# Embedding gathers issued in bursts of four, each burst awaited before the next

## What was changed

After every fourth gather of a unit, and after its last one, GpSimd waits on the unit's semaphore until all gathers issued so far for it have landed. A tile's 8, 8 and 4 gathers are thus issued as five bursts of four. To know the value to wait for, `gather` takes the quarter as well.

```diff
+BURST = 4
...
-            def gather(t):
-                for s, f in enumerate(GATHERED):
-                    pool.indirect_dma_start(
-                        rows[:, t, s, :], None, tables[f],
-                        bass.IndirectOffsetOnAxis(ap=idx[:, t, f:f + 1], axis=0)).then_inc(gathered[t][s // T_UNIT], 16)
+            def gather(q, t):
+                for u, (first, n) in enumerate(T_UNITS):
+                    for s in range(first, first + n):
+                        f = GATHERED[s]
+                        pool.indirect_dma_start(
+                            rows[:, t, s, :], None, tables[f],
+                            bass.IndirectOffsetOnAxis(ap=idx[:, t, f:f + 1], axis=0)).then_inc(gathered[t][u], 16)
+                        done = s + 1 - first
+                        if done % BURST == 0 or done == n:
+                            pool.wait_ge(gathered[t][u], 16 * (n * q + done))
+                            settle(pool)
 
             for t in range(TILES):
                 pool.wait_ge(idx_loaded[t], 16)
-                gather(t)
+                gather(0, t)
             with pool.Fori(1, QUARTERS) as q:
                 for t in range(TILES):
                     pool.wait_ge(ring_filled, rows_read(q - 1, t))
                     pool.wait_ge(idx_loaded[t], 16 * (q + 1))
                     settle(pool)
-                    gather(t)
+                    gather(q, t)
```

## What the kernel has to compute

```python
e = jnp.stack([tbl_0[ids[:, 0]], ..., tbl_25[ids[:, 25]]], axis=1)   # (2048, 26, 128)
combined = jnp.concatenate([e, dense_x[:, None, :]], axis=1)         # (2048, 27, 128)
interact = jnp.einsum('bfd,bgd->bfg', combined, combined)
z = interact[:, _TRIU_I, _TRIU_J]                                    # 351 pairs
h = jnp.concatenate([z, r_dense_x], axis=1)
h = jnp.maximum(h @ W_top1 + b_top1, 0.0)                            # 479 -> 512
h = jnp.maximum(h @ W_top2 + b_top2, 0.0)                            # 512 -> 256
y = h @ W_top3                                                       # 256 -> 1
```

## The kernel as it stood

| what | value |
|---|---|
| time, median of 3 runs | 450.22 us (449.77 to 450.31) |
| span of the profiled execution (its own time) | 760.0 us |
| TensorE matmul busy | 441.6 us (58%), mean granted clock 0.811 |
| GpSimd busy | 307.2 us (40%), 320 gathers of 304.9 us |
| VectorE, ScalarE busy | 233.8 us, 204.7 us |
| DMA queue of the gathers | 10240 packets, 20.99 MB, 9.7% of 16 engines |
| chain that ended last | 45% an unknown queue, 36% TensorE |

### One profiled run, no edit

The page is one execution under the profiler, slowest core; times in us unless marked ns, Lnnn a source line. Parts: engine busy times, 40 slices in busy tenths (PEclk is TensorE's granted clock), DMA queues, the critical chain, the costliest instruction groups (busy, mean ns, idle before and its releaser), DMA issues.

```text
span 760.0 us, 6708 instructions
## 1 busy us (share of the span) xinstructions
PE 441.6 (58%) x2174; PEld 352.7 (46%) x2174; DVE 233.8 (31%) x333; ACT 204.7 (27%) x385; POOL 307.2 (40%) x329
## 2 busy tenths in 40 slices
PE   2521228707274936728191874818465592899797
PEld 1310015606153736627171753717343472788695
DVE  2401115302243725011061663203052471532420
ACT  3201015503211303313140211414140130454632
POOL 7777740365454170634527054361707236000000
PEclk9999999956575977959696695968878595899989
DMA  5731110011131011311121011310112001100210
GB/s 157 194 93 52 52 31 1 22 48 33 41 93 31 8 52 28 81 31 28 42 73 54 0 39 31 78 48 8 55 38 75 21 21 48 38 20 1 58 39 19
DMA packets 41220, 35.75 MB, mean 47 GB/s; under 512 B 31401, under 2 KB 34721, under 8 KB 41070
## 3 DMA queue, kind: packets, MB, share of 16 engines
q0 software_dynamic: 10240, 20.99, 9.7%
q1 hardware_dynamic: 28948, 14.37, 7.4%
q10 hardware_dynamic: 2016, 0.19, 0.2%
HBM read 29.77 MB, written 5.76 MB: 47 GB/s over the span
## 4 chain that ended last, share of the span: by engine, by line
another core or an unknown queue 45%; PE 36%; issue 7%; ACT 5%; DVE 4%; DMA 2%; SPq 1%; DVEq 0%; ACTq 0%
PE ring L440 14%; PE mlp L381 4%; PE table_out L381 3%; ACT ct L536 3%; PE mlp L382 3%; DVE one_hot L653 3%; PE table_out L382 3%; PE ring L410 3%; PE mlp L466 2%; PE mlp L475 1%; DMA z<-in_tbl 1%; DVE z L669 1%; PE mlp L468 1%; PE mlp L365 1%
## 5 line engine op out<-in xcount | busy, mean ns | idle before, releaser
L328 POOL DMA_INDIRECT rows<-in_tbl,idx x320 | 304.9, 953 | 335.8 <-DMA idx<-in_ids 241.9
L440 PE MATMUL ring<-ct 128*128 128x108 f32 x1024 | 163.5, 317 | 73.1 <-DVE z L669 67.1
L440 PEld LDWEIGHTS ring<-ct 128*128 128x128 f32 x1024 | 164.1, 234 | 89.6 <-DVE z L669 68.8
L579 ACT COPY z<-ring 27x216 f32<-27x216 f32 x64 | 33.3, 521 | 337.4 <-remote 218.0
L668 DVE COPY z<-ring 27x216 f32<-27x216 f32 x64 | 33.7, 527 | 271.7 <-remote 180.4
L381 PE MATMUL mlp<-one_hot,tab_hi 125*128 125x512 f32 x96 | 55.1, 573 | 98.7 <-DVE one_hot L653 71.9
L653 DVE TENSOR_SCALAR one_hot<-spread_ids,row_no 125x512 fp32r<-125x512 f32 x108 | 77.5, 747 | 112.3 <-remote 72.5
L381 PE MATMUL table_out<-one_hot,tab_hi 125*128 125x512 f32 x96 | 56.7, 590 | 60.8 <-issue 27.3
L410 PE MATMUL ring<-ident,rows 128*128 128x128 f32 x320 | 47.8, 297 | 55.5 <-DVE z L669 29.7
L381 PEld LDWEIGHTS mlp<-one_hot,tab_hi 125*128 125x128 f32 x96 | 22.0, 229 | 117.3 <-DVE one_hot L653 81.7
L653 DVE TENSOR_SCALAR one_hot<-mlp,row_no 125x512 fp32r<-125x512 f32 x72 | 51.0, 748 | 81.9 <-remote 66.2
(11 more groups left out here) (40 smaller groups left out, 249.8 us busy)
## 6 DMA issues: line engine op xcount, KB each, us to landing
z_dram<-z SPq DMA_DIRECT2D x32, 175.5 KB
rows<-in_tbl,idx POOLq DMA_INDIRECT x320
z<-in_tbl SPq DMA_DIRECT2D x6, 500.0 KB
pairs<-z_dram SPq DMA_DIRECT2D x16, 117.0 KB
dense_t<-in_dense_cols SPq DMA_DIRECT2D x1, 1024.0 KB
pairs<-z_dram SPq DMA_DIRECT2D x8, 104.0 KB
w_sb<-in_W_top SPq DMA_DIRECT2D x1, 702.0 KB
w_sb<-in_W_top SPq DMA_DIRECT2D x1, 512.0 KB
```

Of the source, the lines that this page charges most:

```text
L328: pool.indirect_dma_start(rows[:, t, s, :], None, tables[f], bass.IndirectOffsetOnAxis(ap=idx[:, t, f:f + 1], axis=0)).then_inc(gathered[t ...
L440: mm = pe.matmul(ring[r][:, i // 4, (i % 4) * n:(i % 4 + 1) * n], left, right, start=True, stop=True)
L579: act.copy(z_view(t, gu, 0), gram_view((UNITS * t + u) % 2, 0))
```

## A guess before measuring

GpSimd's gather issue was taken as the bound: first gather 3, gathers 400 or 304, waits 192, tail 40, giving 635 or 539 us. The middle, 590 us, was forecast, range 520 to 690.

## Measured

The edit cost 41.7% of the run time.

| | before | after |
|---|---|---|
| time, median of 3 runs | 450.22 us (449.77 to 450.31) | 638.53 us (634.46 to 638.54) |
| ratio | | 1.4166 (95%: 1.4106 to 1.4225) |
| profiled span | 760.0 us | 636.7 us |

The kernel is 188 us slower. The profiled span of after agrees with its time, so this trace can be read without the doubt that lay on the one before. First the page's busy times and slices, which answer to the table and slices of before (PE is TensorE's matmuls, PEld its weight loads, DVE VectorE, ACT ScalarE, POOL GpSimd). The work is the same, spread over more time, and GpSimd is busy for four or five tenths of nearly every slice until the end is near.

The account below looks back on a forecast made before the run.

Parts of the forecast that it names:

- The mechanism: On GpSimd, each of 80 added waits costs the landing of the burst's last gather, which nothing overlaps: 192 us in all.
- The size of a wait: On GpSimd, 2.4 us for each added wait, taken between bounds of 1.8 us and 3.7 us.
- unnamed waits: In the earlier profile, ScalarE and VectorE waited for something the trace doesn't name; 300 us, taken as mostly absent when timed.
- The upper bound, 3.7 us: Most a wait on GpSimd would cost: ScalarE and VectorE waited until about 3.7 us after a tile's last gather.
- The gap of 0.30 us between two gathers: On GpSimd, 0.30 us between gather instructions, perhaps the profiler's: 320 gathers take 400 us with it, 304 us without.
- The term "320 gathers": GpSimd's back-to-back issue of all gathers: 400 us at 1.25 us each, or 304 us if the gap is the profiler's.
- gathers had little slack before: Before the change, GpSimd's 400 us, the first gather's 3 us and the last tile's tail about fill the measured time.
- The tail of 40 us: From the last tile's transposes to the end, about 720 to 760 us in the profile, nothing can be gathered behind: 40 us.
- The way to a faster time: Unnamed waits are real in timed runs and short bursts break them up: about 430 us; chance of faster 0.06.

## Afterwards

### Why the prediction was right, and where its sum was off

The main cause of the measured outcome is that GpSimd, whose back-to-back issue of gathers already filled the time, now stands idle behind each of the 80 bursts until its own last gather has landed, on average 2.38 us beyond its usual pace. In the changed kernel the last gather starts at 594.2 us. In a kernel with the same waits, each for the burst before, it starts at 406.5 us. That is 188 us, all of the slowdown (638.53 - 450.22 = 188 us).

- **The mechanism, that nothing overlaps the landing and every wait adds to GpSimd's time: right.** Only the usual 1.25 us to the next gather runs within the landing. With each wait put on the burst issued one earlier, the kernel took 451.68 us. With 48 waits instead of 80 it took 559.26 us. With a 2.20 us memset on GpSimd in place of each wait it took 610.73 us. The waits as instructions cost 2 us in all; the time in which GpSimd issues nothing costs the rest.
- **The size of a wait, 2.4 us, chosen between 1.8 us (a plain load's landing) and 3.7 us (the end of the unnamed waits behind a burst): right in size, by luck.** Measured, the waits cost 2.10 us (median) and 2.38 us (mean, (594.2 - 406.5) / 79) beyond the 1.25 us pace. The prediction added a whole landing to that pace and nothing else. A landing is 2.5 us from the gather's start (median), but 1.25 us of it are the pace itself, and some 0.8 us that the prediction left out pass between the landing and the next gather. So the two errors partly cancel: 2.5 - 1.25 + 0.8 = 2.05 us for a plain wait. A tail of long waits brings the mean back to 2.38 us: 18 of the 79 cost more than 2.4 us, the first three among them (idle times of 6.68, 5.15 and 7.27 us), while the loads of the start keep the DMA engines busier (0.36 of the first 80 us, 0.20 of the next 80). The upper bound, 3.7 us, came from waits that the timed runs don't contain. The Trainium skill (DMA: Bandwidth & Descriptors, "Anatomy of one DMA — SWDGE (gpsimd) path") gives 2.0 us + bytes / 436e3 for one DMA; for 128 rows of 512 bytes an estimate by that page is 2.15 us, and the trace's 2.5 us decides.
- **The gap of 0.30 us between two gathers: here the sum was off.** The prediction could not tell whether the gap belonged to the profiler, and took the middle of 635 us (with it) and 539 us (without), 590 us. The gap is part of the timed runs. It stands in the trace of the changed kernel, whose span, 636.7 us, agrees with its time. It also fits the time before: the kernel with the later waits gathers from 3.1 to 406.5 us and ends at 450.0 us. The term "320 gathers" is 400 us and not 304 or the 352 us of the middle, and the sum with the gap misses the measured 638.53 us by 4 us. The numbers for deciding were there: 3 + 400 + 40 = 443 us is close to the 450 us of before, which the prediction even wrote down. Without the gap the same sum is 347 us, and something else would have had to hold the kernel before at 450 us. TensorE's chain, measured later at 422 us, could have been that, so the choice was likely and not certain.
- **That gathers had little slack before: right.** With 48 gathers fewer and no waits the kernel took 422.33 us against 449.48 us. TensorE's chain is next, 27 us below or less, since TensorE's mean granted clock was higher there (0.976 against 0.939 to 0.958).
- **The tail of 40 us after the last landing: right.** It runs from 596.7 to 636.7 us.
- **The way to a faster time, unnamed waits that short bursts break up: not borne out.** The trace before has 45% of its chain on a queue that it doesn't name, in a span 310 us longer than the time. In 13 further executions the same kernel had spans of 445.4 to 450.1 us. The kernel with 48 gathers fewer gathers back to back just so, and its span (423.1 us) agrees with its time and has 78% of the chain on TensorE. So those waits are no necessary part of gathering back to back, and the timed runs don't contain them in that amount. What made them in that one execution is open. The 430 us that the prediction gave for this way had no sum behind it.
- **TensorE's lower clock is a follower.** The mean granted clock is 0.796 in the changed kernel and 0.939 with the later waits. The changed kernel's TensorE waits 189.3 us for rows before its transposes, against 26.7 us. Its slower matmuls lie in time in which it would wait anyway: the chain that ended last has 4% of TensorE.

### What to carry to other kernels

Before a wait is put on an issuing engine, ask how much of the span that engine's own issue fills. Here 320 gathers at 1.25 us were 400 of 450 us, and each wait for a fresh landing added 2.1 us (median) to them, though buffers for four tiles lay ahead. If the number in flight has to be limited, wait for the burst before the one just issued: that cost 2 us where waiting for the newest cost 188. And where a profiled span and the time differ, test each doubtful duration against the time itself, by a sum that has to meet it, rather than take the middle of two readings.

### What the runs showed of the hardware

- A gather's record on GpSimd ends 0.94 us after its start, and its rows land 2.5 us after it (median; 2.4 to 7.9 us). The Trainium skill (Perfetto Trace Analysis, "DMA Instruction — SWDGE (GPSIMD)") says that the profiler's end is the end of descriptor generation and not of the data's movement; by that page the trace agrees, with 1.55 us between the two.
- After a landing for which GpSimd waited, some 0.8 us pass before its next gather starts (590.42 - 589.62 us in the changed kernel's trace).
- The usual pace of 1.25 us from one gather's start to the next is the same in all these traces, within a burst issued to an empty queue and back to back. A memset of 2.20 us behind a gather starts with no gap and has 0.17 us after it, so it adds 2.06 us to a burst and not 2.20 (7.06 us from one burst to the next, against 4 x 1.25).
- The idle time after eight gathers (2.37 us) is about that after four (2.33 us), and the median landing is 2.5 us with both: no sign that the transfers fall behind their issue.
